# Reordering one unit's preparation and the clock-keeping products of a selective-scan kernel

**Profiler page.** The page is one execution under the profiler, slowest core; times in us unless marked ns, Lnnn a source line. Parts: engine busy times, 40 slices in busy tenths (PEclk is TensorE's granted clock), DMA queues, the critical chain, the costliest instruction groups (busy, mean ns, idle before and its releaser), DMA issues.

```text
span 251.9 us, 3357 instructions; the slowest of 8 cores (249.2 to 251.9 us)
## 1 busy us (share of the span) xinstructions
PE 224.6 (89%) x991; PEld 85.7 (34%) x991; DVE 214.6 (85%) x290; ACT 146.1 (58%) x301; POOL 155.0 (62%) x85
## 2 busy tenths in 40 slices
PE   7998898897697969999999999999978898988890
PEld 2632342223122223333433334433422342334450
DVE  2739889989788558999999999999969869879994
ACT  2395235895484796479545975398573267043740
POOL 3110342553938829999998999989965863570101
PEclk9999999999689999999999999999999998699997
DMA  6579643001444000444044413442141000000002
GB/s 140 184 200 315 177 69 46 6 0 13 48 56 48 4 3 9 49 56 48 10 47 56 49 17 34 49 56 31 21 49 13 3 0 0 0 3 3 0 3 62
DMA packets 7449, 12.45 MB, mean 49 GB/s; under 512 B 1956, under 2 KB 2212, under 8 KB 7432
## 3 DMA queue, kind: packets, MB, share of 16 engines
q1 hardware_dynamic: 6992, 11.24, 26.8%
q10 hardware_dynamic: 440, 1.00, 1.2%
HBM read 6.07 MB, written 0.39 MB: 26 GB/s over the span
## 4 chain that ended last, share of the span: by engine, by line
PE 51%; DVE 11%; ACT 7%; issue 4%; DVEq 0%
PE psum L780 51%; DVE states L1450 3%; ACT psum L603 2%; DVE states L1311 1%; DVE states L1445 1%; DVE states L1354 1%; ACT x_sq L481 1%; ACT resid L521 1%; DVE x_sq L1414 1%; ACT L559 1%; ACT sz L556 0%; DVE x_rms L1540 0%; ACT x_mid L481 0%; ACT front L666 0%; DVE y_gate L1363 0%
## 5 line engine op out<-in xcount | busy, mean ns | idle before, releaser
L603 ACT ACTIVATE psum<-psum,a_neg 128x512 f32<-128x512 f32 x96 | 59.6, 657 | 45.0 <-PE psum L780 44.7
L780 PE MATMUL psum<-delta,pick 32*128 32x512 f32 x192 | 65.5, 645 | 0.0
L399 POOL TENSOR_TENSOR front<-gamma,c_all 128x1024 f32<-128x1024 f32 x24 | 56.4, 2364 | 14.5 <-DVE gamma L1354 7.2
L399 POOL TENSOR_TENSOR front<-states,c_all 128x1024 f32<-128x1024 f32 x19 | 44.7, 2362 | 20.8 <-DVE du L1330 6.7
L780 PE MATMUL psum<-du,pick 32*128 32x512 f32 x148 | 50.5, 671 | 7.2 <-DVE states L1311 5.9
L1311 DVE TENSOR_TENSOR states<-psum,b_all 128x1024 f32<-128x1024 f32 x37 | 44.9, 1213 | 7.0 <-issue 5.8
L1354 DVE TENSOR_TENSOR_SCAN states<-psum,states 128x512 f32<-128x512 f32 x38 | 46.2, 1251 | 5.0 <-ACT psum L603 4.8
L780 PEld LDWEIGHTS psum<-delta,pick 32*128 32x128 f32 x192 | 20.3, 185 | 36.0 <-issue 32.0
L1354 DVE TENSOR_TENSOR_SCAN gamma<-psum,gamma,states 128x512 f32<-128x512 f32 x24 | 29.2, 1267 | 0.3 <-ACT psum L603 0.2
L414 POOL TENSOR_TENSOR u_drive<-u_drive,b_all 128x1024 f32<-128x1024 f32 x11 | 25.9, 2355 | 0.0
L399 POOL TENSOR_TENSOR gamma<-states,c_all 128x1024 f32<-128x1024 f32 x4 | 9.4, 2362 | 26.6 <-DVE states L1354 19.1
(11 more groups left out here) (158 smaller groups left out, 301.5 us busy)
## 6 DMA issues: line engine op xcount, KB each, us to landing
u_drive<-du SPq DMA_DIRECT2D x22, 256.0 KB
gamma<-in_gamma_t SPq DMA_DIRECT2D x8, 512.0 KB, 9.9
ssm_weights<-in_pack_ssm ACTq DMA_DIRECT2D x1, 708.0 KB, 9.3
front<-in_first SPq DMA_DIRECT2D x1, 504.0 KB, 5.5
ffn_weights<-in_pack_ffn SPq DMA_DIRECT2D x1, 360.0 KB, 12.6
out<-x_rms SPq DMA_DIRECT2D x1, 256.0 KB, 2.7
mix_weights<-in_pack_mix ACTq DMA_DIRECT2D x1, 128.5 KB, 8.4
resid<-in_txt ACTq DMA_DIRECT2D x1, 128.0 KB, 6.0
```

Source lines behind the costliest of these rows:

```text
L399: g_.tensor_tensor(y_part(J), states_of(d, 2 * j, 2), c_all[:, u % 2, :].rearrange("p (o t) -> p o t", o=1).to_broadcast([P, 2, CH]), ALU. ...
L603: a.activation(o[:, :], o[:, :], ACT.Exp, scale=a_neg[:, n:n + 1]).then_inc(decay_done, 1)
L780: return t_.matmul(o, lhsT, rhs, start=start, stop=stop, **kw)
```

**Timings so far.**

| | before |
|---|---|
| time, median of 3 runs (lowest to highest) | 254.15 us (254.03 to 256.43) |
| time of the profiled execution | 253.7 us |
| its span, slowest core (all cores) | 251.9 us (249.2 to 251.9) |
| TensorE products | 224.6 us, 89% of the span |
| VectorE | 214.6 us, 85% |
| GpSimd | 155.0 us, 62% |
| ScalarE | 146.1 us, 58% |
| products of zeros on TensorE | 46 instructions, 25.0 us |
| mean granted TensorE clock, that core | 0.968 |

**Task.**

```python
h = concatenate([tok_ref(x), txt], axis=1)
# attn_ref: for the forward and for the flipped (backward) direction
xz = rmsnorm(x) @ in_proj.T;  xh, z = split(xz, 2)
xc = silu(conv4(xh) + conv_b)
dt, Bm, Cm = split(xc @ x_proj.T, [4, 20])
delta = softplus(dt @ dt_w.T + dt_b)
dA  = exp(delta * A)              # 128 x 16 per token
dBu = delta * Bm * xc
h_t = dA * h_{t-1} + dBu          # the scan over 1536 tokens
y = (sum_n h * Cm + xc * D) * silu(z)
out = y @ out_proj.T
...
h = h + ffn(layernorm(h))         # only the top 767 tokens get the layer
```

**Patch.** On TensorE, unit 1's C rows and unit 0's skip product move ahead of the spreads of pair 9, the convolution of unit 2 moves into the first pair of unit 1 and its gate product to the fifth, and the raw delta, B and C rows of unit 2 move one pair earlier. ScalarE follows: the table session of unit 2 is in front of the decays of pair 11 and not of pair 12. GpSimd finishes unit 2's delta one product earlier, sets the ones row one product earlier, and waits for different semaphores before the fifth and sixth C products. VectorE does the gate product of unit 0 one pair earlier. In the last two units the first final norm's sums on ScalarE move ahead of two pairs of decays; of the zero products in front of the D spreads, unit 4 keeps three of five calls, and the last unit one of twelve in the table (of which nine were issued), while four `keep_side` stand behind pairs 2 to 5.

```diff
--- before.py
+++ after.py
@@ -385,7 +385,8 @@
                     pool.wait_ge(sc_mixed, 4)
                 if J == 4:
                     pool.wait_ge(ret_mm, 2 * NI)
-                    pool.wait_ge(du_done, 2)
+                if J == 5:
+                    pool.wait_ge(s1_done, 2)
                 if J in NORM_AHEAD:
                     pool.wait_ge(ln, NORM_AHEAD[J])
                 if u == NU - 2 and j == 7:
@@ -429,7 +430,7 @@
                         c_product(u, j)
                     else:
                         half_c_product(u, j)
-                    if u == 0 and j == 5:
+                    if u == 0 and j == 4:
                         g_.memset(xl_t[:, :], 1.0).then_inc(ones_row, 1)
                     if j == (4 if u == 1 else 3) and 0 < u < NU - 1:
                         finish_delta(u + 1)
@@ -560,9 +561,9 @@
                 if u == 1:
                     silu_z(0)
                 silu_x(u, SIDE)
-                if u == 2:
-                    silu_z(1)
-                if u > 1:
+                if 1 < u < 4:
+                    silu_z(u - 1)
+                if u > 2:
                     silu_z(u)
                 nc.scalar.preload_act_table_set("natural_log_exp_and_others")
 
@@ -705,38 +706,44 @@
             z_copy(1)
             for u in range(1, NU):
                 for j in range(PAIRS):
-                    if (u, j) == (1, 2):
+                    if (u, j) == (1, 1):
                         session(2)
                     if (u, j) == (NU - 1, 5):
                         root3(1)
+                    if (u, j) == (NU - 2, 5):
+                        copy_out(u - 1)
+                        mean_and_squares3(0)
+                    if (u, j) == (NU - 2, 6):
+                        middle3(0)
                     if pair(u, j) + 2 < NU * PAIRS:
                         decays(pair(u, j) + 2)
                     if (u, j) == (NU - 2, 7):
                         root3(0)
                     if (u, j) == (1, 0):
                         normed(1)
+                    if (u, j) == (1, 4):
                         z_copy(2)
-                    if (u, j) == (1, 1):
                         new_resid(1)
-                    late = 1 if u == 1 else 0
                     if u + 1 < NU:
                         if j == 0 and u > 1:
                             session(u + 1)
-                        if j == 1 + late:
+                        if j == 1:
                             raw(u + 1)
-                        if j == 2 + late:
+                        if j == 2:
                             softplus(u + 1)
                             b_copy(u + 1)
-                        if j == 3 + late:
+                        if j == 3:
                             c_copy(u + 1)
                     if (u, j) == (NU - 1, 0):
                         turned(0)
+                    if (u, j) == (NU - 1, 1):
                         weight_row(0)
-                    if j == (5 if u < NU - 1 else 1):
                         copy_out(u - 1)
-                    if (u, j) in ((NU - 2, 6), (NU - 1, 2)):
-                        mean_and_squares3(u + 2 - NU)
-                        middle3(u + 2 - NU)
+                    if j == 5 and u < NU - 2:
+                        copy_out(u - 1)
+                    if (u, j) == (NU - 1, 2):
+                        mean_and_squares3(1)
+                        middle3(1)
                     if u + 2 < NU and j == 6:
                         z_copy(u + 2)
                     if u == NU - 1 and j == 6:
@@ -836,6 +843,8 @@
                 if u == 1:
                     pe.wait_ge(prep_v, 7)
                     pe.wait_ge(c_copied, 2)
+                if u == 2:
+                    pe.wait_ge(c_copied, 3)
                 at_least(pe, added, u - 2)
                 mm(SIDE[:, :], gate_w[:, d, :], x_pair[:, at:at + CH]).then_inc(z_mm, 1)
 
@@ -847,7 +856,9 @@
                     pe.wait_ge(prep_v, 1)
                 if u == 1:
                     pe.wait_ge(prep_v, 7)
-                if u > 1:
+                if u == 2:
+                    pe.wait_ge(z_copied, 2)
+                if u > 2:
                     pe.wait_ge(z_copied, u + 1)
                 mm(target[:, :], tap_w[:, d, 0, :], x_pair[:, o:o + CH], stop=False)
                 mm(target[:, :], tap_w[:, d, 1, :], x_pair[:, o + 2:o + 2 + CH], start=False).then_inc(conv_mm, 1)
@@ -888,6 +899,8 @@
                 pe.wait_ge(gated, u + 1)
                 if u < NU - 1:
                     pe.wait_ge(c_copied, min(u + 3, NU))
+                    if u == 0:
+                        pe.wait_ge(z_copied, 3)
                     if u == NU - 2:
                         pe.wait_ge(row_copied, 1)
                     o = SIDE
@@ -925,11 +938,14 @@
                 pe.wait_ge(zeros_set, 1)
                 mm(bank[DL_BANK + 2 * (J % 2)][:, :], zeros[:, 0:P], zeros[:, :])
 
+            def keep_side():
+                pe.wait_ge(added, NU - 1)
+                mm(SIDE[:, :], zeros[:, 0:P], zeros[:, :])
+
             def fill(u, j):
 
                 middle = {1: 1, 4: 1, 6: 1}
-                light = {1: middle, 2: middle, 3: middle, 4: {**middle, 7: 2},
-                         5: {0: 2, 1: 2, 2: 1, 3: 1, 5: 3, 6: 2, 7: 1}}
+                light = {1: middle, 2: middle, 3: middle, 4: {1: 1, 4: 1, 7: 1}, 5: {0: 1}}
                 return light[u].get(j, 0)
 
             def spread_du(J, i):
@@ -1074,24 +1090,31 @@
                 spread_du(8, i)
             for i in range(2):
                 spread_delta(8, i)
+            c_rows(1)
+            skip(0)
             for i in range(2):
                 spread_du(9, i)
-            c_rows(1)
+            sums(0)
             spreads(9, 10)
-            skip(0)
-            for J in (0, 1):
-                sums(J)
             conv_z(1)
-            for J in range(2, 6):
-                sums(J)
+            sums(1)
             for J in range(PAIRS, END):
                 u, j = divmod(J, PAIRS)
-                if (u, j) == (NU - 1, 1):
-                    weight_rows(0)
                 if J + 2 < END:
                     for _ in range(fill(u, j)):
                         keep_clock(J + 2)
-                    if (u, j) in ((NU - 2, 6), (NU - 1, 0), (NU - 1, 4)):
+                    if J == PAIRS:
+
+                        for i in range(2):
+                            spread_delta(J + 2, i)
+                        turn(1)
+                        sums(2)
+                        for i in range(2):
+                            spread_du(J + 3, i)
+                        conv_x(2, SIDE)
+                        for k in range(3, 6):
+                            sums(k)
+                    elif (u, j) in ((NU - 2, 6), (NU - 1, 0), (NU - 1, 4)):
 
                         for i in range(2):
                             spread_delta(J + 2, i)
@@ -1102,25 +1125,23 @@
                             spread_delta(J + 2, i)
                             if J + 3 < END and not by_pool(J + 3):
                                 spread_du(J + 3, i)
-                if j == (2 if u == 1 else 1):
+                if (u, j) == (NU - 1, 1):
+                    weight_rows(0)
+                if j == 1:
                     skip(u)
                 if J % 2 == 0:
                     sums(J - 2)
                     sums(J - 1)
-                if u == 1 and j == 0:
-                    turn(1)
-                    conv_z(2)
-                if u == 1 and j == 1:
-                    conv_x(2, SIDE)
                 if u + 1 < NU:
-                    late = 1 if u == 1 else 0
-                    if j == 1 + late:
+                    if j == 1:
                         raw_delta(u + 1)
-                    if j == 2 + late:
+                    if j == 2:
                         b_rows(u + 1)
-                    if j == 3 + late:
+                    if j == 3:
                         c_rows(u + 1)
-                    if j == 4 + late:
+                    if j == 4:
+                        if u == 1:
+                            conv_z(2)
                         project(u - 1)
                 if u + 2 < NU:
                     if j == 6:
@@ -1132,6 +1153,8 @@
                         turn3(0)
                     if j == 1:
                         project(u - 1)
+                    if 2 <= j < 6:
+                        keep_side()
                     if j == 6:
                         weight_rows(1)
                     if j == 7:
@@ -1494,10 +1517,10 @@
                 u, j = divmod(J, PAIRS)
                 if J + 1 < END and not by_pool(J + 1):
                     products(J + 1)
-                if (u, j) == (1, 1):
+                scans(J)
+                if (u, j) == (1, 0):
                     image_norm(1)
-                scans(J)
-                if j == (2 if u == 1 else 1):
+                if j == 1:
                     gate(u - 1)
                 if u == NU - 2 and j == 7:
```

**Predicted.** The prediction took VectorE to set the pace, with its idle time as what can be won: 254.15 - 3.5 (unit 1) - 3 (last units) = 247.6 us, 8 times in 10 between 244.5 and 252.3.

**Outcome.**

| | before | after |
|---|---|---|
| time, median (lowest to highest), 4 runs each | 254.61 us (254.03 to 256.43) | 250.63 us (250.25 to 250.96) |
| time of the profiled execution | 253.7 us | 250.25 us |
| its span, slowest core (all cores) | 251.9 us (249.2 to 251.9) | 248.5 us (245.0 to 248.5) |

What follows compares the result with a forecast made beforehand.

Steps and rivals of the forecast that it cites:

- VectorE sets the pace and its idle time is what can be won: Both changed stretches: VectorE's scans and products run back to back except where ScalarE's decays come late.
- Unit 1 wins 3.5 us: Unit 1: of 5.8 + 1 us, 3.5 counted as won, against an estimated gate wait of 2 to 3 us.
- The waits of 2.45 and 3.34 us for decays: Unit 1's scans: first wait behind TensorE's chain from turn to D spread, second behind the session's two table loads.
- The session one pair earlier runs while VectorE has work: Unit 1: convolution goes ahead and the table session one pair earlier, while VectorE still has work; no separate size.
- The gate product one pair earlier waits 2 to 3 us: Unit 0's gate, one pair earlier: VectorE waits an estimated 2 to 3 us for sums behind the convolution.
- The sum of unit 1: Unit 1's total: 3.5 us counted as won out of 5.8 + 1 us.
- C rows and skip in the idle gap keep the clock at full, worth about 1 us: TensorE's 2.41 us idle time in unit 1: filling it makes D and U spreads end about 1 us sooner.
- The last units win 4.3 us of waits and lose 1.3 us to the clock, 3 in all: Last unit: removed zeros end 4.3 us of waits; a clock fall delaying spreads loses 1.3, so 3 are won.
- the wait of 1.73 us: Last unit: scans waited 1.73 us behind four zero instructions of 1.88 us; claimed to go with them.
- the wait of 2.62 us: Last unit: scans waited 2.62 us behind six zero instructions of 4.03 us; claimed to go with them.
- The rival, half clock for six pairs and 259.5 us: Last unit without zeros: about 2 us more per pair, 12 in all, 259.5 us; slower by over 1%: 0.08.

**Why the prediction was wrong.**

The kernel got faster, as forecast, but by 4.0 us where 6.5 were forecast (247.6 us forecast, 250.63 us measured). Below, the lead at a pair is how much sooner its first scan starts than in the kernel before, counted from the first scan of all, as a mean of the cores; pairs 8 to 15 are unit 1, pair 38 stands ahead of all that the change does in the last two units, and pair 47 is the last. The main cause of the measured gain is unit 1's earlier preparation of unit 2: at the start of pair 38 the lead is 3.42 us. The main cause of what is missing is TensorE's clock: behind the removed zero products it fell to 1.2 GHz sooner in the last two units, and for 15.8 us per core, not 3.4 us. With just two zero products put back the kernel took 248.19 us, ratio 0.9724 in place of 0.9863.

- **VectorE sets the pace and its idle time is what can be won.** Right where the clock is at full: the steps between scans from pair 16 to pair 38 take the same in both kernels within 0.4 us. At half clock TensorE sets it.
- **Unit 1 wins 3.5 us.** Right as a lead: 3.42 us at pair 38, and 3.12 us with that part alone. The waits of 2.45 and 3.34 us for decays are gone. But alone it brought only 2.2 us of time, since 1.44 us of the lead went to a clock at half for 6.8 us per core in the last units, where it had been 3.4.
- **The session one pair earlier runs while VectorE has work.** Half right: ScalarE's two table loads of 1.28 us each end at 79.8 us and the next decays wait 2.30 us more for the D spread, so the chain on TensorE bounds them. The Trainium skill, "ScalarE: Activation LUTs", section "What ACT_TABLE_LOAD costs", has 1283 ns for a load, and the trace agrees. It adds a drain of 1380 ns for each switch; before the change the decays began at 90.44 us, 0.02 us behind the end of the load, and no such drain shows here.
- **The gate product one pair earlier waits 2 to 3 us.** Mis-sized: it waited 4.66 us on the slowest core and 4.26 us on one whose clock had not fallen in unit 1. Putting that product back one pair gave 0.75 us at pair 38, so the rest of that wait lay over another one. The sum of unit 1 came out right in part by luck: the lead ahead of the gate was 1.77 us and not about 1, and at pair 15 a wait that stood at 0.90 us grew to 2.35 us, which the forecast did not have.
- **C rows and skip in the idle gap keep the clock at full, worth about 1 us.** The lead at pair 8 is 1.41 us, but with that step alone it was 0.28 us and the clock still fell on seven of eight cores. The clock there is not kept by this step alone.
- **The last units win 4.3 us of waits and lose 1.3 us to the clock, 3 in all.** This is the step that failed: the lead grew by 0.20 us from pair 38 to pair 47. With this part alone the lead was 0.14 us at pair 47 and the time 0.5% lower. Both of its terms were off. The win was too large: the wait of 1.73 us stood on all eight cores, and taking it away gave 1.81 us at pair 43, but the wait of 2.62 us stood on the slowest core and one other alone, whose clock was at half there; on the other six the same zeros ran with no wait behind them, so taking them away gave 0.67 us in the mean (2.95 to 3.62 us from pair 46 to pair 47), and two of those six cores had spans of 251.6 and 251.8 us, as long as the slowest within 0.3 us. The earlier norm sums, which the forecast did not price, gave 0.97 us from pair 38 to pair 40. These are 3.45 us won. The loss was set too small: 2.43 us from pair 40 to pair 42 and 0.83 us from pair 43 to pair 44, 3.3 us together, with the clock at half. With two zero products put back these were a loss of 0.44 us and a gain of 0.54 us, and the lead at pair 47 was 6.56 us. The forecast priced the zero products by what they delay, and took their other effect as a small number without a row to rest it on.
- **The rival, half clock for six pairs and 259.5 us** (its own terms, 254.15 + 12 - 6.5, give 259.65). The mechanism came, for pairs 40 to 43, but a pair did not lose 2 us each time: the lead fell by 2.43 us from pair 40 to pair 42, and was back at 3.77 us at pair 43, where one of the removed waits had stood, with the clock still at half on seven of eight cores.

That the half clock costs this time, and is not merely there beside it, shows in cores of one program: with two zero products put back, pairs 40 to 44 took 15.5 us on three cores with a full clock and 18.0 us on three that had it at half for 6.8 us of that stretch.

What the clock wants is not settled. On core 0 of the kernel after, TensorE was idle for 1.33 us while the U spreads waited for a product, and its clock fell at the end of that idle time; in the kernel before the same core was idle there for 1.43 us and kept its clock. In the 4 us ahead of that moment it was busy for 2.71 us in the kernel after and for 2.60 us in the kernel before. That taking the zero products away brings the long fall about is shown; how is not.

**What to carry to other kernels.**

Before a filler product is taken away, find the rows in which the clock is at full because of it, and price the stretch behind it at both clocks: here two such products of about 0.95 us each were worth 3.5 us. Before a wait is counted as won, look for it on every core: one of 2.62 us stood on two of eight and gave 0.67 us. Measure a change at a fixed point of the work in every core (here the start of a pair's scan), not only by the end: with unit 1's part alone a lead of 3.1 us at pair 38 was 1.7 us at the last pair. An idle time of the pacing engine is worth its length only if nothing else ends at the same place: cutting one of 4.66 us to 0.98 us gave 0.75 us.

**What the runs showed of the hardware.**

With unit 1's part alone, the same program in the same execution lost the clock for 10.2 us in the last units on one core and not at all on another, with spans of 251.4 and 245.7 us. Nine of the ten times of that kernel run from 250.72 to 253.58 us, while the four of the kernel after, in which six cores have the clock at half for 17.1 us, run from 250.25 to 250.96 us: here a stretch that always falls is steadier than one that sometimes does. The Trainium skill, "TensorE: Matmul & The Clock Gate", section "What's actually happening", says that the state depends on how busy the engine has been of late, and that one kernel measures different counts of slow products depending on the phase in which it starts. The spread between the cores fits that, though no run here shows the phase. The Trainium skill, in the section "HAM oscillation — how this bites in real kernels" of that page, tells of waits for DMA that lower the clock; here the wait ahead of the fall was one for a VectorE product, and 1.33 us long on core 0.
